# Layer-1 attention heads computed transposed, with unsplit fp32 matmuls in 32-column tiles

### Which function is being tuned?

```python
x = layernorm(x + L0(x))
# L1, per graph: 8 heads, 32 columns each
q, k, v = x @ Wq.T + bq, x @ Wk.T + bk, x @ Wv.T + bv
scores = einsum('bhqd,bhkd->bhqk', q, k) / sqrt(32)
attn = softmax(where(adj == 0, -inf, scores), axis=-1)
out = einsum('bhqk,bhkd->bhqd', attn, v).reshape(b, n, 256)
x = layernorm(x + out @ Wo.T + bo)
x = layernorm(x + L2(x))     # GAT with 4 heads, output GAT, feed-forward
x = layernorm(x + L3(x))
```

### What was edited?

The probabilities are normalised by GpSimd before they are transposed; the transposes go to one fp32 tile, copied by VectorE, in two buffers. The heads of a unit become four plain fp32 matmuls: the 32 columns of `val` (unsplit) are the weights, 128 columns of transposed probabilities move, and each head's result lands on 32 partitions of its own, so the output is already transposed. The stage `oT` is gone: ScalarE and VectorE split the output, with the bias, unit by unit. `ORDER` is another list.

```diff
-g.val = both_at(i, 8, "val", flat)
-g.pT, g.sm, g.onat = both_at(i, 4, "pT", [P, R * P]), at(i, 6, "sm", [P, R, P]), at(i, 7, "onat", flat)
-g.oT = both_at(i, 11, "oT", halves)
+g.val = at(i, 8, "val", flat)
+g.pT, g.sm = (at(i, 4, "pT_even", [P, R * P]), at(i, 9, "pT_odd", [P, R * P])), at(i, 6, "sm", [P, R, P])
+g.oT = at(i, 5, "oT_hi", halves, F32R), at(i, 7, "oT_lo", halves, F32R)
 # GpSimd, stage e
+pool.wait_ge(S["s_p"], g.nth(f"e{u}"))
+pool.wait_ge(S["s_rec"], g.nth(f"e{u}"))
+nc.gpsimd.tensor_tensor(g.sm[:], g.sm[:], g.s1rec[:, u % 2].unsqueeze(2).to_broadcast([P, R, P]),
+                        ALU.mult).then_inc(S["s_pn"], 1)
 # ScalarE: the split of v and of pT goes
-high("p1_hi", g.nth(f"p{u}"), g.pT[0][:], g.bank(u % 2), "p1_ps")
+high("o_hi", g.nth(f"o{u}"), g.oT[0][:, t, node(b)], g.bank(u % 2, slice(0, P)), "o_ps", bias=colsb[:, BV, t:t + 1])
 # VectorE
-low("p1_lo", g.nth(f"p{u}"), g.pT[1][:], g.bank(w), g.pT[0][:], "p1_hi")
+dve.wait_ge(S["p1_ps"], g.nth(f"p{u}"))
+V.tensor_copy(g.pT[u % 2][:], g.bank(u % 2)).then_inc(S["p1"], 1)
-V.tensor_tensor(g.onat[...], g.bank(b, slice(0, P))..., g.s1rec..., ALU.mult).then_inc(S["o_n"], 1)
+dve.wait_ge(S["o_hi"], g.nth(f"o{u}"))
+V.scalar_tensor_tensor(g.oT[1][:, t, node(b)], g.bank(u % 2, slice(0, P)), colsb[:, BV, t:t + 1],
+                       f(g.oT[0][:, t, node(b)]), ALU.add, ALU.subtract).then_inc(S["o_lo"], 1)
 # TensorE, stage s
-pe.wait_ge(S["o_n"], g.nth(f"o{u - 2}"))
+pe.wait_ge(S["o_lo"], g.nth(f"o{u - 2}"))
 # TensorE, stage p
-pe.wait_ge(S["s_p"], g.nth(f"e{u}"))
+pe.wait_ge(S["s_pn"], g.nth(f"e{u}"))
 # TensorE, stage o
-pe.wait_ge(S["p1_lo"], g.nth(f"p{u}"))
+pe.wait_ge(S["p1"], g.nth(f"p{u}"))
 for r in range(R):
     d = t * P + r * DH
-    last = three(pe, g.bank(b, slice(r * DH, (r + 1) * DH)), part(g.pT, ALL, slice(r * P, (r + 1) * P)),
-                 part(g.val, ALL, b, slice(d, d + DH)), True, True)
+    last = T_.matmul(g.bank(u % 2, slice(0, P))[r * DH:(r + 1) * DH], g.val[:, b, d:d + DH],
+                     g.pT[u % 2][:, r * P:(r + 1) * P], start=True, stop=True)
-def oT1(g):
-    pe.wait_ge(S["o_n"], g.nth("o3"))
-    transposes(g, g.onat, 0).then_inc(S["oT1_ps"], 1)
...
 # ORDER, its stretch around the first heads of pair 0
-av0.3 W3.0 n0.3 k.2 n0b.3 o0.0 s0.1 e1.0 e0.1 v.2 s2.0 p0.1 p1.0 s1.1 x1T.3 o1.0 e1.1 e2.0 stk.0 q.3 o0.1 p2.0 s3.0 k.3
+p0.0 e1.0 av0.3 stk.1 s0.1 w2.0 x1T.2 o0.0 W3.0 s1.1 p1.0 n0.3 q.2 stq.2 s2.0 e0.1 xr.2 k.2 n0b.3 e2.0 v.2 o1.0 p0.1
```

More of the change, by code:

```diff
@@ L53 @@
 ORDER = [x.split(".") for x in """
-    masks.0 x0.0 W0.0 Wq.0 x0.1 wh_0.0 wh_1.0 wh_0.1 wh_1.1 g0b.0 g0c.0 g0a.0 g0b.1 pt0.0 g0c.1 g0a.1 av0.0 Wk.0 Wv.0 n0.0
-    x0.2 Wo.0 pt0.1 n0b.0 Wh.0 xr.0 x0.3 x1T.0 wh_0.2 av0.1 wh_1.2 n0.1 q.0 k.0 n0b.1 wh_0.3 v.0 g0b.2 wh_1.3 g0a.2 Wout.0
-    g0c.2 pt0.2 g0a.3 x1T.1 w1.0 av0.2 q.1 n0.2 v.1 g0b.3 n0b.2 stq.0 g0c.3 s0.0 s1.0 w2.0 k.1 x1T.2 e0.0 xr.1 p0.0 pt0.3 q.2
-    av0.3 W3.0 n0.3 k.2 n0b.3 o0.0 s0.1 e1.0 e0.1 v.2 s2.0 p0.1 p1.0 s1.1 x1T.3 o1.0 e1.1 e2.0 stk.0 q.3 o0.1 p2.0 s3.0 k.3
@@ L58 @@
[L58 to L67, removed]
@@ L68 @@
-    n3.1 g3c.3 o3T.2 pt3.3 n3b.1 mm1.0 av3.3 x3T.1 f1.2 am.0 f1h.2 o3T.3 mm0.1 mm1.1 f1.3 f1h.3 f2.2 n2.2 n2b.2 f2.3 n3.2
-    n2.3 n3b.2 n2b.3 n3.3 x3T.2 n3b.3 n4.0 am.1 n4.1 mm0.2 x3T.3 n4b.0 mm1.2 n4b.1 mm0.3 am.2 mm1.3 n4.2 am.3 n4.3 n4b.2
-    n4b.3""".split()]
+    masks.0 x0.0 x0.1 W0.0 wh_0.0 Wq.0 Wk.0 wh_1.0 wh_0.1 wh_1.1 g0a.0 g0a.1 g0b.0 g0b.1 g0c.0 pt0.0 x0.2 g0c.1 av0.0 n0.0
+    pt0.1 n0b.0 xr.0 av0.1 x0.3 x1T.0 Wv.0 Wo.0 wh_0.2 wh_1.2 n0.1 k.0 q.0 stq.0 g0a.2 v.0 Wh.0 n0b.1 x1T.1 xr.1 g0b.2
@@ new lines @@
+    wh_0.3 wh_1.3 g0c.2 k.1 stk.0 q.1 stq.1 v.1 Wout.0 s0.0 s1.0 pt0.2 g0a.3 g0b.3 e0.0 av0.2 n0.2 g0c.3 pt0.3 w1.0 n0b.2
+    p0.0 e1.0 av0.3 stk.1 s0.1 w2.0 x1T.2 o0.0 W3.0 s1.1 p1.0 n0.3 q.2 stq.2 s2.0 e0.1 xr.2 k.2 n0b.3 e2.0 v.2 o1.0 p0.1
+    x1T.3 s3.0 e1.1 o0.1 xr.3 p2.0 e3.0 q.3 p1.1 s2.1 stk.2 stq.3 k.3 p3.0 e2.1 o1.1 o2.0 o3.0 s0.2 s1.2 s3.1 e0.2 p2.1 e3.1
+    v.3 wo.0 n1.0 p0.2 e1.2 p3.1 o2.1 o0.2 n1b.0 o3.1 p1.2 s2.2 x2T.0 o1.2 stk.3 s0.3 e2.2 wo.1 s3.2 e0.3 n1.1 p2.2 e3.2
+    er.0 p0.3 s1.3 n1b.1 o2.2 p3.2 e1.3 o0.3 x2T.1 o3.2 s2.3 p1.3 wo.2 n1.2 x2.0 er.1 n1b.2 x2.1 e2.3 xb.0 xb.1 xb.2 g2a0.0
@@ new lines @@
+    g2b0.0 g2a1.0 g2b1.0 o1.3 x2T.2 g2c0.0 g2a0.1 g2a1.1 g2b0.1 g2c1.0 er.2 s3.3 g2b1.1 g2c0.1 p2.3 e3.3 g2a0.2 g2a1.2
+    g2b0.2 g2c1.1 g2d0.0 o2.3 p3.3 g2d1.0 x2.2 g2d0.1 g2d1.1 o3.3 gx0.0 g2b1.2 gx0.1 gx1.0 wo.3 g2c0.2 g2c1.2 gx1.1 n1.3
+    hT0.0 hT1.0 n1b.3 g2d0.2 g2d1.2 hh0.0 hT0.1 hT1.1 x2T.3 hh1.0 hT2.0 hT3.0 er.3 hh0.1 hh1.1 hh2.0 hh3.0 hT2.1 hh2.1 hT3.1
+    x2.3 g2a0.3 g2a1.3 gx0.2 wh3_0.0 hh3.1 g2b0.3 wh3_1.0 g2b1.3 g2c0.3 gx1.2 g3a.0 g2c1.3 wh3_0.1 g3b.0 hT0.2 g2d0.3 g2d1.3
+    hh0.2 hT1.2 xb.3 wh3_1.1 g3c.0 gx0.3 hh1.2 hT2.2 gx1.3 pt3.0 hT3.2 hh2.2 g3a.1 g3b.1 av3.0 hh3.2 g3c.1 hT0.3 hT1.3 pt3.1
@@ new lines @@
+    o3T.0 hh0.3 hh1.3 wh3_0.2 av3.1 hT2.3 hT3.3 f1.0 o3T.1 f1h.0 hh2.3 hh3.3 wh3_1.2 f2.0 n2.0 n2b.0 n3.0 f1.1 f1h.1 wh3_0.3
+    wh3_1.3 g3a.2 g3a.3 g3b.2 g3b.3 g3c.2 f2.1 n3b.0 g3c.3 pt3.2 pt3.3 n2.1 av3.2 av3.3 o3T.2 x3T.0 o3T.3 f1.2 f1h.2 n2b.1
+    n3.1 mm0.0 n3b.1 f1.3 f1h.3 f2.2 n2.2 x3T.1 f2.3 n2.3 n2b.2 n3.2 n2b.3 n3.3 n3b.2 mm1.0 mm0.1 mm1.1 n3b.3 x3T.2 am.0
+    am.1 x3T.3 n4.0 n4.1 mm0.2 mm1.2 n4b.0 out.0 mm0.3 mm1.3 am.2 n4b.1 n4.2 am.3 n4.3 out.1 n4b.2 out.2 n4b.3 out.3""".split()]
@@ L183, in __init__ @@
                 g.wh, g.xT, g.kk = both_at(i, 2, "wh", flat), both_at(i, 4, "xT", halves), both_at(i, 6, "kk", halves)
-                g.val, g.xr = both_at(i, 8, "val", flat), at(i, 10, "xr", flat)
+                g.val, g.xr = at(i, 8, "val", flat), at(i, 10, "xr", flat)
                 g.m0 = g.xt[:, 0].rearrange("p (g n) -> p g n", g=G)
@@ L190, in __init__ @@
                 g.ks, g.qs = (at(i, u, n, [3 * DH, R, C, G * P], F32R) for u, n in ((0, "ks"), (11, "qs")))
-                g.pT, g.sm, g.onat = both_at(i, 4, "pT", [P, R * P]), at(i, 6, "sm", [P, R, P]), at(i, 7, "onat", flat)
-                g.oT, g.x2n = both_at(i, 11, "oT", halves), at(i, 13, "x2n", flat)
+                g.pT, g.sm = (at(i, 4, "pT_even", [P, R * P]), at(i, 9, "pT_odd", [P, R * P])), at(i, 6, "sm", [P, R, P])
+                g.oT = at(i, 5, "oT_hi", halves, F32R), at(i, 7, "oT_lo", halves, F32R)
+                g.x2n = at(i, 13, "x2n", flat)
                 g.x2, g.bT, g.xb = both_at(i, 0, "x2", flat), both_at(i, 2, "bT", halves), at(i, 14, "xb", flat)
@@ L217, in build @@
             x_in0 x_in1 x_in2 x_in3 xt_hi xt_lo wh_ps wh_hi wh_lo ec0 ed0 z0_ps g0_m g0_l g0_top g0_p g0_r p0_ps p0_hi p0_lo av0_ps
-            y0 n0_st n0_rs x1 x1T_ps x1T_hi x1T_lo xr q_ps q_hi q_lo k_ps k_hi k_lo v_ps v_hi v_lo
-            stack0 stack1 stack2 stack3 s_ps smax sneg s_p s_rec p1_ps p1_hi p1_lo o_ps o_n oT1_ps o_hi o_lo wo_ps
+            y0 n0_st n0_rs x1 x1T_ps x1T_hi x1T_lo xr q_ps q_hi q_lo k_ps k_hi k_lo v_ps v
+            stack0 stack1 stack2 stack3 s_ps smax sneg s_p s_rec s_pn p1_ps p1 o_ps o_hi o_lo wo_ps
             y1 n1_st n1_rs x2 x2T_ps x2T_hi x2T_lo x2_hi x2_lo xb er_ps ec2 ed2
@@ L378, in x1_plus, with normalised, fn @@
                 nc.gpsimd.tensor_tensor(g.xr[:], g.xn[:], row["bo"], ALU.add).then_inc(S["xr"], 1)
+            def normalised(u):
+                def fn(g):
+                    pool.wait_ge(S["s_p"], g.nth(f"e{u}"))
+                    pool.wait_ge(S["s_rec"], g.nth(f"e{u}"))
+                    nc.gpsimd.tensor_tensor(g.sm[:], g.sm[:], g.s1rec[:, u % 2].unsqueeze(2).to_broadcast([P, R, P]),
+                                            ALU.mult).then_inc(S["s_pn"], 1)
+                return fn
             def n1(g):
@@ L430, in _ @@
                 **{n: weight_low(n) for n in SPLIT},
-                "x0": x0, "n0": n0, "xr": x1_plus, "xb": x2_plus, "n1": n1, "x2": x2_low, "g2c0": g2c(0), "g2c1": g2c(1),
+                "x0": x0, "n0": n0, "xr": x1_plus, "e0": normalised(0), "e1": normalised(1), "e2": normalised(2), "e3": normalised(3),
+                "xb": x2_plus, "n1": n1, "x2": x2_low, "g2c0": g2c(0), "g2c1": g2c(1),
                 "hh0": h_low(0), "hh1": h_low(1), "hh2": h_low(2), "hh3": h_low(3), "o3T": oT_, "f1h": f1h,
@@ L505, in v @@
                 act.wait_ge(S["prep"], PREP.index("Wa") + 1)
-                high("v_hi", g.all, g.val[0][:].rearrange("p g d -> p (g d)"), g.bank(0), "v_ps")
+                high("v", g.all, g.val[:].rearrange("p g d -> p (g d)"), g.bank(0), "v_ps")
             def probs(u):
@@ L518, in probs, with heads @@
                 return fn
-            def probsT(u):
+            def heads(u):
+                t, b = divmod(u, G)
                 def fn(g):
-                    if u:
-                        act.wait_ge(S["o_ps"], g.nth(f"o{u - 1}"))
-                    high("p1_hi", g.nth(f"p{u}"), g.pT[0][:], g.bank(u % 2), "p1_ps")
-                return fn
-            def oT1(g):
-                for t in range(C):
```

(35 more changed lines are left out.)

### What does the profiler show before the change?

The page is one execution under the profiler, slowest core; times in us unless marked ns, Lnnn a source line. Parts: engine busy times, 40 slices in busy tenths (PEclk is TensorE's granted clock), DMA queues, the critical chain, the costliest instruction groups (busy, mean ns, idle before and its releaser), DMA issues. The chain is left out here.

```text
span 318.0 us, 4551 instructions; the slowest of 8 cores (310.1 to 318.0 us)
## 1 busy us (share of the span) xinstructions
PE 235.5 (74%) x1536; PEld 219.3 (69%) x1536; DVE 217.2 (68%) x587; ACT 152.4 (48%) x442; POOL 102.2 (32%) x109
## 2 busy tenths in 40 slices
PE   0074335535865899999989899899899999685670
PEld 0074235524765899999989789799799998474440
DVE  0854898795567636434787788667645578987985
ACT  1214501611353736614656469999877833451020
POOL 0400961160127000000141542635535554352432
PEclk9996575955778958555998999999999999999596
DMA  6998000340324434200000000000000000000011
GB/s 160 329 327 301 5 0 2 90 104 5 84 57 102 104 94 104 57 3 0 0 3 0 2 0 4 0 2 0 1 2 0 2 3 0 0 2 1 0 66 66
DMA packets 9255, 16.55 MB, mean 52 GB/s; under 512 B 2064, under 2 KB 4368, under 8 KB 8720
## 3 DMA queue, kind: packets, MB, share of 16 engines
q1 hardware_dynamic: 9232, 16.26, 17.8%
HBM read 8.92 MB, written 1.05 MB: 31 GB/s over the span
## 5 line engine op out<-in xcount | busy, mean ns | idle before, releaser
L364 POOL TENSOR_TENSOR n_ve<-n_mv,eps_t 128x2 f32<-128x2 f32 x20 | 4.0, 199 | 114.5 <-DVE n_mv L753 114.5
L515 ACT ACTIVATE sm<-ps,s1neg 128x128 f32<-128x128 f32 x64 | 22.6, 378 | 13.3 <-DVE s1neg L818 11.6
L402 POOL TENSOR_TENSOR hT_lo<-he,hT_hi 128x512 fp32r<-128x512 f32 x16 | 20.5, 1292 | 18.7 <-ACT hT_hi L574 18.7
L231 PE MATMUL ps<-val_lo,pT_hi 128*128 128x32 f32 x64 | 18.9, 296 | 1.5 <-DVE pT_lo L721 1.5
L233 PE MATMUL ps<-val_hi,pT_hi 128*128 128x32 f32 x64 | 19.7, 308 | 0.0
L232 PE MATMUL ps<-val_hi,pT_lo 128*128 128x32 f32 x64 | 19.7, 308 | 0.0
L231 PE MATMUL ps<-w_lo,xT_hi 128*128 128x258 f32 x16 | 6.3, 394 | 18.1 <-DVEq L690 18.1
L901 DVE SCALAR_TENSOR_TENSOR he<-he,ps 128x512 f32<-128x512 f32 x16 | 11.0, 685 | 12.4 <-ACT he L449 12.4
L231 PE MATMUL ps<-hT_lo,w_hi 128*128 128x256 f32 x64 | 18.5, 288 | 0.0
L231 PE MATMUL ps<-wh_lo,w_hi 128*128 128x256 f32 x32 | 12.1, 379 | 8.3 <-DVE wh_lo L721 8.3
L231 PE MATMUL ps<-w_lo,hT_hi 128*128 128x258 f32 x64 | 18.2, 284 | 0.0
(11 more groups left out here) (235 smaller groups left out, 967.6 us busy)
## 6 DMA issues: line engine op xcount, KB each, us to landing
qs<-xT_hi SPq DMA_DIRECT2D x32, 64.0 KB, 2.0
ks<-kk_hi SPq DMA_DIRECT2D x32, 64.0 KB, 2.0
xt<-in_x_t SPq DMA_DIRECT2D x4, 256.0 KB, 10.8
xn<-in_x_n SPq DMA_DIRECT2D x4, 256.0 KB, 12.1
raw_Wqkvo<-in_weights SPq DMA_DIRECT2D x1, 1024.0 KB, 8.2
att_h<-in_att_rows SPq DMA_DIRECT2D x2, 512.0 KB, 11.1
raw_Wh<-in_weights SPq DMA_DIRECT2D x1, 1024.0 KB, 14.3
raw_Wout<-in_weights SPq DMA_DIRECT2D x1, 1024.0 KB, 17.7
```

Of the source, the lines that this page charges most:

```text
L231: nc.tensor.matmul(dst, a[0], b[1], start=start, stop=False)
L364: nc.gpsimd.tensor_tensor(ve, var, eps_t[:], ALU.add).then_inc(S[n + "_rs"], 1)
L402: nc.gpsimd.tensor_tensor(g.hT[1][:, h], g.he[:, h % 2].rearrange("p (c n) -> p c n", c=C), f(g.hT[0][:, h]), ALU.subtract).then_inc(S["h_ ...
L515: last = nc.scalar.activation(g.sm[:, r], g.bank(u % 2, slice(r * P, (r + 1) * P)), ACT.Exp, bias=g.s1neg[:, u % 2, r:r + 1], scale=SCALE, ...
```

### How long did it take before?

| | before |
|---|---|
| time, median of 3 runs | 321.73 us (321.12 to 324.02) |
| span of the profiled execution, slowest core | 318.0 us (cores from 310.1) |
| busy over the span: PE, DVE, ACT, POOL | 235.5, 217.2, 152.4, 102.2 us |
| PE busy in 0-64 us and in 64-96 us | 24.5 and 19.3 us |
| PE busy in 96-120 us and in 144-168 us | 19.4 and 23.2 us (of 24 each) |
| PE busy in 192-256 us and in 256-318 us | 61.5 and 41.7 us |
| transposes of the heads' output, 16 matmuls | 3.4 us |
| exponentials `sm`, ACT, mean of one of 128x128 | 378 ns and 217 ns to read the sum |
| split of the transposed probabilities: `pT_hi` on ACT, `pT_lo` on DVE | 9.3 and 10.8 us |

### What happened to the run time?

The kernel now needs 12.2% less time.

| | before | after |
|---|---|---|
| time, median of 4 runs each, one chip | 321.74 us | 283.13 us (282.48 to 284.02) |
| ratio of the times | | 0.878, 95% interval 0.873 to 0.884 |
| span of the profiled execution, slowest core | 318.0 us | 280.7 us |
| busy: PE, DVE, ACT, POOL | 235.5, 217.2, 152.4, 102.2 us | 208.9, 202.3, 145.1, 118.4 us |

What follows compares the result with a forecast made beforehand. The prediction took TensorE to bound the kernel where the change acts: 61.7 us removed less 22.8 added is 39 net, of which a little over half, 22 us, was counted as gain, giving 300 us, range 286 to 314.

Steps and rivals of the forecast that it cites:

- TensorE sets the pace where the change acts: In 120-144 and 168-192 us TensorE is busy 23.51 and 22.47 of 24 us; every matmul removed there should shorten the stretch.
- Removed 61.7 us, added 22.8, net 39: On TensorE, small head matmuls (58.3 us) and output transposes (3.4) go, 64 fp32 matmuls (22.8) come: 39 us less.
- GpSimd gets 16.6 us, where it has room: GpSimd takes 16 multiplications of 1040 ns, 16.6 us, being busy only 0 and 7.4 us in the two stretches.
- VectorE becomes the next limit in the later stages: In the later stages VectorE, at about 211 us busy, was to be the next limit.
- what was counted: Splits and copies: VectorE loses about 6 us, ScalarE about 7 us, since probabilities are now copied once.
- A little over half of the net, 22 us: Whole kernel: of 39 us net, 22 come back; GpSimd lengthens each unit's chain by about 1.1 us, loads and tail stay.
- I count nothing for the clock: TensorE's clock, 0.60 in 120-144 us, may rise with longer matmuls or fall with new gaps; counted as nothing.
- The strongest counter-case: Heads: fp32 matmuls cost about 1 us each, 64 us for 64, so nothing is removed; 328 us; chance of slower 0.05.

### Why was the prediction wrong?

**The main cause.** The gain is not that of the new heads with a list that follows; it is an interaction. The new heads under the old list took 313.98 us and the old heads under the new list 313.70, each 7 us under the 320.92 of the kernel before on that chip, while both together gave 38.6 (321.74 to 283.13). The new list, in which the input of layer 2 of the first pair is ready at 111 instead of 154 us, gives TensorE less to wait for: with the old heads its idle time on the slowest core fell from 82.5 to 69.6 us. But the same matmuls then took 242.8 instead of 235.5 us of TensorE, at a lower clock: through 130 to 170 us the granted clock was 0.50 on the slowest core and 0.60 to 0.63 on the others, and at half clock a unit's twelve small matmuls take 2.57 us instead of 1.30. Put back beside the new heads, twelve matmuls of 32 columns per unit cost 17.3 us (300.41), and twelve of 256 columns, as dense in time at full clock, 5.4 (288.53). In the other direction, the new heads under the old list took 19.4 us of work off TensorE but raised its idle time by 13.5 us, and it waited 13.6 us for GpSimd's normalisation, against 1.3 us under the new list. Together the busy time is 26.6 us lower than before and the idle time 10.7 us, and nothing comes back.

**"TensorE sets the pace where the change acts."** Right for the small matmuls, but not for all work: with the four heads of a unit forced into one column tile a unit took 1.06 us instead of 0.42, and 10 us more in the heads changed nothing (283.02 us). The granted clock was a little higher in that run (0.884 to 0.905 by core, against 0.873 to 0.887), so that TensorE's busy time grew by 4.7 us only. Why it went up was not tested.

**"Removed 61.7 us, added 22.8, net 39."** Both terms were mis-sized. Durations of overlapping records were added up: the 192 small matmuls stood at 58.3 us, yet they start 0.11 us apart while each is 0.26 us long. They are 20.8 us of TensorE at full clock, and were 29.0 us on the profiled core, which ran part of them at half clock. The 64 new ones are 7.4 us instead of 22.8, since four column tiles run side by side. The net of 39 us was 26.6 us of TensorE's busy time, the effect of the list and the clock included. The Trainium skill, "TensorE: Matmul & The Clock Gate", Part 3, "Measured speedup vs the span model", has 2.38 times for three column tiles of 32 with 512 moving columns; the runs here show the same kind of gain for four tiles with 128, 1.06 against 0.42 us, 2.5 times.

**"GpSimd gets 16.6 us, where it has room."** Right in size, 16.6 us. That it matters where its step stands in the list was not seen.

**"VectorE becomes the next limit in the later stages."** The changed steps took off what was counted, 5.4 us of about 6 on VectorE and 6.8 of about 7 on ScalarE. But VectorE was busy for 202.3 us, not 211, and did not become the limit: in 168-192 us TensorE was busy for 24.00 of 24 us and VectorE for 14.21.

**"A little over half of the net, 22 us."** This is the step that failed outright. It priced the heads alone at 22 us, which were worth 7 us, and put the rearranged list at nothing, though the diff rewrites it. That the sum came within 17 us of the 283.13 is two errors against each other: the heads alone were overpriced and their interplay with the list was left out. Given the new heads the list is worth 30.9 us: the new list up to the first heads alone gave 15.0 (298.99), from there on alone 13.2 (300.75).

**"I count nothing for the clock."** It was worth several microseconds. TensorE's busy time fell by 26.6 us, where the heads account for 15.2 us at full clock and the output transposes for 3.4; the other 8 us are, by estimate, the clock, whose mean on the slowest core rose from 0.836 to 0.873. Beside the new heads, the clock was the larger part of what small matmuls cost: 11.9 of 17.3 us were gone when the same number moved 256 columns. In 120-144 us the granted clock rose from 0.60 to 0.86. The strongest counter-case, fp32 matmuls near 1 us each, did not arise: four of them take 0.42 us side by side, and 1.06 us even in one column tile.

**What stays open.** Of the 30.6 us that the new heads give under the new list, the small matmuls carry 12 to 17: leaving out two of three products of the old heads gave 12.1, adding twelve small matmuls to the new ones cost 17.3. The other 13 or more are not shown to come from any one thing. They lie in TensorE's busy time (242.8 against 208.9 us), not in its waiting (69.6 against 71.8). What else went, the stage of output transposes and its splits at the end of each pair, the low part of `val`, the two-step split of the probabilities, was not tried one by one. The second buffer is not among them (282.38 us without it). Nor is it shown that the small matmuls alone hold the clock down under the old heads: with two thirds of them left out, the granted clock averaged over the cores stayed at 0.833 to 0.841.

### What carries over to other kernels?

Read what a stream of matmuls costs from start to start of its records, not from their durations, and at which clock. When a diff changes an operation and the order of the engines' work, price four kernels, not two: neither half, each half alone, and both. Split the span of each into busy and idle time of the engine that sets the pace. Here one half took work off TensorE and gave most of it back as waiting, the other took off waiting and gave half of it back as slower work. Twelve added matmuls of 32 columns per unit cost three times what twelve of 256 columns cost, with the granted clock lower beside the first, so the clock belongs beside every busy time.

### What was not expected of the hardware?

Adding 192 matmuls of 256 columns raised the granted clock on the slowest core in 70 to 120 us from 0.83 to 0.89 and in 120 to 160 us from 0.83 to 0.91, and 22 us of added TensorE time (192 at 0.117 us) cost 5.4 us. In 80 to 120 us all eight cores had 0.99 or 1.00, against 0.83 to 0.87 without the addition. A busy TensorE did not bring the full clock here: with the old heads under the new list the slowest core stood at 0.50, the lower of its two levels (1.2 of 2.4 GHz), through 40 us in which the records show it busy for 38.3; the other seven, as busy, had 0.60 to 0.63. The Trainium skill, "TensorE: Matmul & The Clock Gate", section "What's actually happening", has the throttled state as the default, which activity releases; the two levels agree. Its section "HAM oscillation" puts the low clock down to idle gaps between bursts of matmuls; here it held with hardly a gap, while 138 of the 173 recorded matmuls moved 128 columns or fewer, and the measurement decides.

The page "TensorEngine Tiling (Array Packing)" of the Trainium skill, under "When to Use Tiling", advises for a moving side of 32 columns to swap the operands and to use four column tiles, as this change does. Here the swap came with the change as a whole, and the tiling itself was worth nothing in time (283.02 us with one tile, 283.13 with four).
